# Softmax in a fused attention and experts kernel: row maxima and sums on VectorE, one exponential per half tile on ScalarE

## The chip, the cores and the metric

The kernel runs on one core of a Trainium2 chip. The metric is the device time of one execution in microseconds, the median of several runs. Before the change it is 347.43 us (three runs, 347.11 to 347.8).

## What is computed

Patches of 32 images are embedded, 77 text tokens are appended, and one block of windowed attention and one of routed experts follow, all in float32:

```python
h = _L0_tok_ref(x, W_lin, b_lin, class_token, position_embeddings)   # (32, 37, 256)
h = jnp.concatenate([h, txt], axis=1)                                # (32, 114, 256)
h = h + _L0_attn_ref(_layernorm(h, axis=-1), Wq, Wk, Wv, Wo)
h = h + _L0_ffn_ref(_layernorm(h, axis=-1), gate_w, expert_w)

# attention: only the first 64 tokens of each image form a window; 16 heads of 16
scores = jnp.einsum('bnqhd,bnkhd->bnhqk', q, k) / jnp.sqrt(dh)
attn = jax.nn.softmax(scores, axis=-1)
ctx = jnp.einsum('bnhqk,bnkhd->bnqhd', attn, v)
# experts: 8 of 256x256, the two with the largest logits, weighted by a softmax of the two
```

## The kernel before

The 64 window tokens of two images form a tile of 128 rows, so there are 16 window tiles; the other 50 tokens of each image make 13 tiles of rest rows. A stage (the code says superstep) works on four images: it does the softmax, values and output projection of two window tiles (t = 2s and 2s + 1), prepares embedding, norm, q, k and v of the next stage's two tiles, and runs the experts for three tiles (slots 0 to 2: one of rest rows and two older window tiles). There are eight stages: stage 0 is written out and stages 1 to 6 are a hardware loop, both from the same function `superstep`; the last stage has an order of its own, written by hand behind the loop, and the remaining expert tiles follow it.

Every engine has its own list of instructions, in an order written by hand, and waits for counted semaphores. Float32 products are made of three products of a high and a low part: ScalarE copies the rounded high part (`x_hi`), VectorE or GpSimd subtracts it to give the low part (`x_lo`).

TensorE's order in `superstep` (lines 1083 to 1140) interleaves the parts of attention with `experts(x, slot, c)`, c from 0 to 3: six matrix products into one of two banks (`XB[c % 2]`). VectorE (lines 818 to 865) takes each bank with two multiply-adds (line 670), and TensorE's next chunk into that bank waits for `chunk_used`.

The softmax of tile t: `scores` writes two half tiles of 128x512 (b = 0, 1) into `SP_`, the score bank; a half tile is 8 groups of 64 columns, and each group of each row is one softmax. `softmax_max` (VectorE, line 703) takes the negated maxima, `softmax_exp` (ScalarE, line 466) the exponentials with their sums, `transpose_prob` (TensorE, line 1015) transposes `prob` into the score bank, and `prob_hi` and `prob_lo` split it for `values`. `softmax_inverse` (VectorE, line 710) makes the reciprocals of the sums and `take_context` (line 720) multiplies by them.

The order around these steps on VectorE, in `superstep`:

- `softmax_max(2s)`, then `norm2_lo`, `take_embedding` (line 682) and the first expert pair;
- `softmax_inverse(2s)` (line 712), then an expert pair, `norm1_lo(s + 1, 0)` (line 700), an expert pair, `take_context(2s)`, `softmax_max(2s + 1)`, `norm1_lo(s + 1, 1)`;
- `softmax_inverse(2s + 1)`, then an expert pair (it needs the gate weights `wfull` from GpSimd), `norm2_lo` of the next tile (line 648), `take_context(2s + 1)`, `top_two`, `v_minus_first`, `context_lo` (line 732).

On TensorE, `transpose_norm2(x[2], 2)` (line 1118) stands behind a wait for `x1_lo_done` of both halves (line 1117), that is for `norm1_lo(s + 1, 1)`; `logits` of the next tile (line 1134) waits for `norm2_lo`, and `project_out` (line 1139) for `context_lo`.

Of the kernel before, what the change touches and what calls it, by code (L numbers as in the profile page):

```python
# [34 lines left out]
ALU = mybir.AluOpType  # L35
ACT = mybir.ActivationFunctionType
AX_X = mybir.AxisListType.X

P = 128
# [4 lines left out]
WIN = 64  # L44
# [17 lines left out]
def fusion_kernel(nc, xT, wlinT, embT, txt_win, rest, rest_last, wqkvo, gateT, expT, consts,  # L62
                  out_win, out_rest, out_rest_last):
    ctx = ExitStack()
    with ctx:
        def sb(name, shape, dt=F32):
            return ctx.enter_context(nc.sbuf_tensor(name, shape, dt))

        def bank(name, shape):
            return ctx.enter_context(nc.psum_tensor(name, shape, F32))  # L70

        def sem(name):
            return ctx.enter_context(nc.semaphore(name))
# [39 lines left out]
        neg_max = sb("neg_max", [P, 2, 8])  # L113
        prob = sb("prob", [P, 8, 2, WIN])
        ssum = sb("ssum", [P, 8, 2])
# [30 lines left out]
        SP_ = bank("score_bank", [P, 2, 512])  # L146
# [15 lines left out]
            norm1_ready x1T_done x1_hi_done x1_lo_done norm2_ready x2T_done x2_hi_done x2_lo_done  # L162
            q_done q_taken q_hi_done q_lo_done k_done k_taken k_hi_done k_lo0_done k_lo_done
            v_done v1_taken vr_ready v2_ready v3_ready
            score_done max_done exp_done inv_done pT_done pT_hi_done pT_lo_done pv_done attn_ready
            cT_done cT_hi_done cT_lo_done wo_done res_done
            logit_done logit_taken top_val index_done ex_done den_done index_float
            weight0_done weight1_done placed_done weights_ready
# [1 line left out]
        m = {n: sem(n) for n in names.split()}  # L170

        def wait(eng, name, value):

            if not (isinstance(value, int) and value <= 0):
                eng.wait_ge(m[name], value)

        def wait_apart(eng, name, value):


            if not isinstance(value, int):  # L180
                eng.wait_ge(m["consts_ready"], 1)
            wait(eng, name, value)
# [246 lines left out]
        def _(act):  # L429
# [36 lines left out]
            def softmax_exp(t, b):  # L466

                wait(act, "max_done", 2 * t + b + 1)
                for c in range(8):
                    i = act.activation(prob[:, c, b], SP_[:, b, WIN * c:WIN * (c + 1)], ACT.Exp,  # L470
                                       bias=neg_max[:, b, c:c + 1], accum_out=ssum[:, c, b:b + 1])
                if b == 1:
                    i.then_inc(m["exp_done"], 1)

# [94 lines left out]
            def superstep(s):  # L569
                norm2_hi(tile_no(s, 1), 1)  # L570
                softmax_exp(2 * s, 0)
                softmax_exp(2 * s, 1)
                gate_exp(tile_no(s, 1), 1)
                prob_hi(2 * s)
# [6 lines left out]
                norm1(s + 1, 1)  # L581
                norm1_hi(s + 1, 1)
                softmax_exp(2 * s + 1, 0)
                context_hi(2 * s)
                softmax_exp(2 * s + 1, 1)
# [49 lines left out]
        def _(dve):  # L635
# [67 lines left out]
            def softmax_max(t):  # L703

                for b in range(2):
                    wait(dve, "score_done", 2 * t + b + 1)
                    dve.tensor_reduce(neg_max[:, b], SP_[:, b].rearrange("p (c k) -> p c k", k=WIN), AX_X,  # L707
                                      ALU.max, negate=True).then_inc(m["max_done"], 1)

            def softmax_inverse(t):  # L710
                wait(dve, "exp_done", t + 1)
                dve.reciprocal(sinv[:], ssum[:]).then_inc(m["inv_done"], 1)

            def prob_lo(t):
# [103 lines left out]
            def superstep(s):  # L818
                x = [tile_no(s, n) for n in range(3)]
                acc = [rst_at(rest_of(s))] + [rst_at(2 + n) if first(s) else win_at(2 * s - 2 + n)  # L820
                                              for n in range(2)]
                softmax_max(2 * s)
                norm2_lo(x[1], 1)
                take_embedding(s + 1)
# [7 lines left out]
                prob_lo(2 * s)  # L832
                window_stats(s + 1, 1)
                softmax_inverse(2 * s)
                experts(x[0], 0, 3, acc[0])
                norm1_lo(s + 1, 0)
                experts(x[1], 1, 0, acc[1])
                take_context(2 * s)
                softmax_max(2 * s + 1)
                norm1_lo(s + 1, 1)  # L840
                experts(x[1], 1, 1, acc[1])
# [7 lines left out]
                prob_lo(2 * s + 1)  # L849
                experts(x[1], 1, 3, acc[1])  # L850
                softmax_inverse(2 * s + 1)
                experts(x[2], 2, 0, acc[2])
                if first(s):
# [15 lines left out]

            acc = [rst_at(rest_of(S_LAST)), win_at(T_A - 2), win_at(T_A - 1)]  # L870
            softmax_max(T_A)
            norm2_lo(X[1], 1)
            experts(X[0], 0, 0, acc[0])
# [4 lines left out]
            prob_lo(T_A)  # L878
            norm2_lo(X[2], 2)
            softmax_inverse(T_A)  # L880
            experts(X[1], 1, 0, acc[1])
            experts(X[1], 1, 1, acc[1])
# [369 lines left out]
```

## Time and profile before

| | |
|---|---|
| median of the runs | 347.43 us (347.11 to 347.8) |
| span of the profiled execution | 345.9 us |
| instructions | 7908 |
| TensorE, VectorE, ScalarE, GpSimd busy | 94%, 75%, 65%, 53% |
| one stage in the loop | 36.0 us |
| mean granted TensorE clock | 0.984 |

The busy times are those of one execution under the profiler, whose own time is the span in the table; the median is of runs without it. In the rows further down, an instruction's line is often that of a helper: line 437 is every copy of ScalarE, line 930 every split product of TensorE. `L` and a number is a line of the kernel. A row of a timeline gives the start in us from the span's start and the duration. Instructions of one engine can overlap a little at their ends, so that two of 0.69 us take 1.29. What stands in brackets is how long the engine was idle before the instruction, and what released it.

### The profile page before, as it was taken

The page shows a single profiled execution, that of the slowest core. Times are in us where ns is not written, and L with a number is a line of the kernel's source. Part 1 is how long each engine was busy: PE and PEld are TensorE (multiplying, and loading weights), DVE is VectorE, ACT ScalarE, POOL GpSimd, SP SyncE. Part 2 cuts the span into 40 slices and gives each one's busy share as a digit, 9 for nine tenths or more (in the row PEclk, how much of TensorE's full clock was granted, in tenths as well). Part 3 has the DMA queues.
Part 4 walks back from the last instruction along what each step waited for, and adds up shares of the span by engine and source line. Part 5 has one row for each costly group of instructions (what it writes and reads, how often), then busy time and mean ns, then how long its engine had stood idle before and what let it go on. Part 6 is the DMA issues. An engine that isn't in the chain of part 4 may idle for free.

```text
span 345.9 us, 7908 instructions
## 1 busy us (share of the span) xinstructions
PE 326.5 (94%) x2502; PEld 285.0 (82%) x2502; DVE 260.4 (75%) x665; ACT 226.1 (65%) x783; POOL 181.7 (53%) x372
## 2 busy tenths in 40 slices
PE   1669899999999999999999999999999999999995
PEld 1448878988998889888889898988898898887874
DVE  4476888877878686869686968686868778788775
ACT  1556768865697669765986499739974897672100
POOL 5477760797147914692368317750866066634140
PEclk9959999999999999999999999999999999999999
DMA  7960200001000100020001000200000000000000
GB/s 239 404 219 2 63 22 1 17 15 54 16 17 14 52 15 12 3 66 15 0 15 66 15 0 15 64 17 0 15 15 0 15 15 17 15 19 16 17 15 23
DMA packets 9168, 14.05 MB, mean 41 GB/s; under 512 B 1108, under 2 KB 6484, under 8 KB 8970
## 3 DMA queue, kind: packets, MB, share of 16 engines
q1 hardware_dynamic: 8432, 12.95, 11.1%
q10 hardware_dynamic: 720, 0.91, 0.8%
q8 instruction: 8, 0.13, 0.2%
q14 instruction: 8, 0.07, 0.1%
HBM read 10.11 MB, written 3.74 MB: 40 GB/s over the span
## 4 chain that ended last, share of the span: by engine, by line
PE 88%; ACT 3%; DVE 3%; POOL 2%; DMA 2%; issue 1%; SPq 0%; DVEq 0%; POOLq 0%
PE expert_bank L930 45%; PE proj_bank L930 10%; PE proj_bank L964 7%; PE score_bank L930 6%; PE value_bank L1030 5%; PE score_bank L1019 4%; PE small_bank L930 3%; PE small_bank L947 3%; PE norm_t_bank L936 2%; DMA wlin<-wlinT 2%; ACT prob L470 1%; PE small_bank L1038 1%; PE norm_t_bank L979 1%; PE small_bank L972 1%; DVE v_rest L749 1%; ACT v_bd L437 1%
## 5 line engine op out<-in xcount | busy, mean ns | idle before, releaser
L930 PE MATMUL expert_bank<-e_hi,x_hi 128*128 128x512 f32 x232 | 99.6, 429 | 1.5 <-DVE e_lo L793 1.5
L930 PE MATMUL expert_bank<-e_hi,x_lo 128*128 128x512 f32 x232 | 92.2, 398 | 0.0
L930 PE MATMUL expert_bank<-e_lo,x_hi 128*128 128x512 f32 x232 | 92.0, 397 | 0.0
L470 ACT ACTIVATE prob<-score_bank,neg_max 128x64 f32<-128x64 f32 x256 | 76.4, 352 | 4.7 <-DVE neg_max L707 4.6
L670 DVE SCALAR_TENSOR_TENSOR win<-expert_bank,wfull,win 128x256 f32 (+1 forms) x128 | 61.5, 480 | 9.8 <-PE expert_bank L930 3.5
L470 ACT ACTIVATION_READ_ACCUMULATOR prob<-score_bank,neg_max 128x1 f32 x256 | 63.0, 246 | 0.0
L670 DVE SCALAR_TENSOR_TENSOR rst<-expert_bank,wfull,rst 128x256 f32<-128x256 f32 (+1 forms) x104 | 49.6, 477 | 16.3 <-PE expert_bank L930 13.0
L309 POOL TENSOR_TENSOR ve<-mv,eps_col 128x1 f32<-128x1 f32 x32 | 7.2, 223 | 94.9 <-DVE mv L640 94.9
L930 PEld LDWEIGHTS expert_bank<-e_hi,x_lo 128*128 128x128 f32 x232 | 44.0, 189 | 10.7
L930 PEld LDWEIGHTS expert_bank<-e_hi,x_hi 128*128 128x128 f32 x232 | 44.1, 190 | 9.9 <-DVE e_lo L793 1.9
L930 PEld LDWEIGHTS expert_bank<-e_lo,x_hi 128*128 128x128 f32 x232 | 44.3, 191 | 5.9
L362 POOL TENSOR_TENSOR k_lo<-k_bd,k_hi 128x1024 fp32r<-128x1024 f32 x15 | 35.9, 2394 | 7.9 <-ACT k_hi L437 7.9
L437 ACT ACTIVATE x_hi<-norm_t_bank 128x256 fp32r<-128x256 f32 x45 | 17.9, 399 | 32.5 <-PE norm_t_bank L936 20.7
L964 PE MATMUL proj_bank<-xg,wlin 128*128 128x144 f32 x192 | 26.7, 299 | 7.1 <-DMA wlin<-wlinT 7.1
L964 PEld LDWEIGHTS proj_bank<-xg,wlin 128*128 128x128 f32 x192 | 25.5, 200 | 7.2 <-issue 7.0
L437 ACT ACTIVATE pT_hi<-score_bank 128x1024 f16<-128x1024 f32 x16 | 16.4, 1023 | 20.3 <-PE score_bank L1019 20.2
L440 ACT ACTIVATE norm<-win,shift,rstd 128x256 f32 (+1 forms) x32 | 18.7, 601 | 16.0 <-POOL shift L315 15.8
L348 POOL TENSOR_SCALAR wsel<-const,topf,wexp 128x8 f32<-128x8 f32 x58 | 22.8, 399 | 4.3 <-issue 3.0
L716 DVE TENSOR_TENSOR pT_lo<-score_bank,pT_hi 128x1024 f16<-128x1024 f32 x16 | 19.6, 1225 | 3.8 <-ACT pT_hi L437 3.4
L1030 PEld LDWEIGHTS value_bank<-v_bd,pT_hi 128*128 128x128 f16 x384 | 19.2, 98 | 2.6 <-issue 2.0
L357 POOL TENSOR_TENSOR q_lo<-q_bd,q_hi 128x512 fp32r<-128x512 f32 x16 | 20.6, 1287 | 0.9 <-ACT q_hi L437 0.3
L707 DVE TENSOR_REDUCE neg_max<-score_bank 128x8 f32<-128x512 f32 x32 | 20.6, 685 | 0.4
(102 smaller groups left out, 794.9 us busy)
## 6 DMA issues: line engine op xcount, KB each, us to landing
xg<-xT SPq DMA_DIRECT2D x8, 432.0 KB, 3.2
e_raw<-expT SPq DMA_DIRECT2D x4, 512.0 KB, 7.9
out_win<-win SPq DMA_DIRECT2D x16, 128.0 KB, 1.7
out_rest<-rst SPq DMA_DIRECT2D x12, 128.0 KB, 1.7
rst<-rest SPq DMA_DIRECT2D x1, 1280.0 KB, 11.4
wlin<-wlinT SPq DMA_DIRECT2D x2, 384.0 KB, 6.9
win<-txt_win SPq DMA_DIRECT2D x2, 378.0 KB
w_raw<-wqkvo ACTq DMA_DIRECT2D x1, 512.0 KB, 7.7
```

Of the source, the lines that this page charges most:

```text
L348: pool.tensor_scalar(wsel[:, slot, n], iota_e[:], topf[:, slot, n:n + 1], w, ALU.is_equal, ALU.mult).then_inc(m["placed_done"], 1)
L357: pool.tensor_tensor(pair(q_lo, j), pair(q_bd, j), pair(q_hi, j).bitcast(F32), ALU.subtract).then_inc(m["q_lo_done"], 1)
L362: pool.tensor_tensor(pair(k_lo, j), pair(k_bd, j), pair(k_hi, j).bitcast(F32), ALU.subtract).then_inc(m["k_lo_done"], 1)
L437: return act.activation(out, in_, ACT.Copy, **kw)
L440: return act.activation(out, src, ACT.Identity, scale=rstd[:, bass.ds(n, 1)], bias=shift[:, bass.ds(n, 1)])
L470: i = act.activation(prob[:, c, b], SP_[:, b, WIN * c:WIN * (c + 1)], ACT.Exp, bias=neg_max[:, b, c:c + 1], accum_out=ssum[:, c, b:b + 1])
L670: i = dve.scalar_tensor_tensor(out=acc, in0=XB[c % 2][:, D * n:D * (n + 1)], scalar=wfull[:, slot, e:e + 1], in1=acc, op0=ALU.mult, op1=AL ...
L707: dve.tensor_reduce(neg_max[:, b], SP_[:, b].rearrange("p (c k) -> p c k", k=WIN), AX_X, ALU.max, negate=True).then_inc(m["max_done"], 1)
L716: dve.tensor_tensor(pT_lo[:].rearrange("p c q -> p (c q)"), SP_[:].rearrange("p b n -> p (b n)"), pT_hi[:].rearrange("p c q -> p (c q)"), ...
L930: i = pe.matmul(out, lhs, rhs, start=(n == 1), stop=(n == 3 * len(terms)))
L964: i = pe.matmul(PR[:, GB * NPATCH * c:GB * NPATCH * (c + 1)], wlin[:, k, P * c:P * (c + 1)], xg[:, k], start=(k == 0), stop=(k == KF - 1))
L1030: i = pe.matmul(O_[:, c].rearrange("p b h d -> p (b h d)"), pr[:, c], v_bd[v][:, 8 * j + c].rearrange("p b d -> p (b d)"), start=(n == 0), ...
```

## The change

VectorE no longer gives only the negated maxima: a second instruction adds them to the scores and writes the difference to `prob`. The exponential of ScalarE then reads and writes `prob` in place, one instruction of 128x512 for a half tile, with no bias and no accumulator. The sums are made by VectorE in `softmax_inverse`, with one reduction over `prob` (128x1024) ahead of the reciprocal. Two semaphores are new: `max_part` orders the subtraction behind the maximum, `sum_done` the reciprocal behind the sums; both are waits of VectorE for its own previous instruction. `max_done`, for which ScalarE waits, is now given by the subtraction. Nothing is changed in the orders of the engines.

```diff
             def softmax_exp(t, b):
 
                 wait(act, "max_done", 2 * t + b + 1)
-                for c in range(8):
-                    i = act.activation(prob[:, c, b], SP_[:, b, WIN * c:WIN * (c + 1)], ACT.Exp,
-                                       bias=neg_max[:, b, c:c + 1], accum_out=ssum[:, c, b:b + 1])
+                i = act.activation(prob[:, :, b], prob[:, :, b], ACT.Exp)
                 if b == 1:
                     i.then_inc(m["exp_done"], 1)
 
@@ softmax_max, in the loop over b
                     wait(dve, "score_done", 2 * t + b + 1)
-                    dve.tensor_reduce(neg_max[:, b], SP_[:, b].rearrange("p (c k) -> p c k", k=WIN), AX_X,
-                                      ALU.max, negate=True).then_inc(m["max_done"], 1)
+                    score = SP_[:, b].rearrange("p (c k) -> p c k", k=WIN)
+                    dve.tensor_reduce(neg_max[:, b], score, AX_X, ALU.max,
+                                      negate=True).then_inc(m["max_part"], 1)
+                    wait(dve, "max_part", 2 * t + b + 1)
+                    dve.tensor_tensor(prob[:, :, b], score,
+                                      neg_max[:, b].unsqueeze(2).to_broadcast([P, 8, WIN]),
+                                      ALU.add).then_inc(m["max_done"], 1)
 
             def softmax_inverse(t):
                 wait(dve, "exp_done", t + 1)
+                dve.reduce_sum(ssum[:], prob[:], AX_X).then_inc(m["sum_done"], 1)
+                wait_apart(dve, "sum_done", t + 1)
                 dve.reciprocal(sinv[:], ssum[:]).then_inc(m["inv_done"], 1)
```

## Rows read from the trace of the kernel before

**Rows 1.** page, part 1 (engines' busy time) and part 4 (the chain that ended last).

```profile
PE 326.5 (94%) x2502; PEld 285.0 (82%) x2502; DVE 260.4 (75%) x665; ACT 226.1 (65%) x783; POOL 181.7 (53%) x372
...
PE 88%; ACT 3%; DVE 3%; POOL 2%; DMA 2%; issue 1%; SPq 0%; DVEq 0%; POOLq 0%
```

**Rows 2.** waits view, engine PE: engine line waited for: us in total, times, longest us.

```profile
PE norm_t_bank L979 <- ACT norm L440: 2.7, 2, 2.2
```

**Rows 3.** windows view, one loop body: length, busy (count) of PE, PEld, DVE, ACT, POOL, PEclk.

```profile
215.00:251.00 36.00, 36.00 (x296) 32.02 (x296) 27.57 (x71) 26.69 (x96) 19.56 (x40) 1.00 0.07 23
```

**Rows 4.** lines view by shape, ScalarE: group xcount | busy us, mean ns | idle before.

```profile
L470 ACT ACTIVATE prob<-score_bank,neg_max 128x64 f32<-128x64 f32 x256 | 76.4, 352 | 4.7 <-DVE neg_max L707 4.6
...
L470 ACT ACTIVATION_READ_ACCUMULATOR prob<-score_bank,neg_max 128x1 f32 x256 | 63.0, 246 | 0.0
...
L437 ACT ACTIVATE q_hi<-q_bd 128x512 fp32r<-128x512 f32 x16 | 10.0, 627 | 0.2
```

**Rows 5.** lines view by shape, VectorE.

```profile
L707 DVE TENSOR_REDUCE neg_max<-score_bank 128x8 f32<-128x512 f32 x32 | 20.6, 685 | 0.4
...
L716 DVE TENSOR_TENSOR pT_lo<-score_bank,pT_hi 128x1024 f16<-128x1024 f32 x16 | 19.6, 1225 | 3.8 <-ACT pT_hi L437 3.4
```

**Rows 6.** timeline, VectorE, one loop body: start us, us, instruction [idle before <-releaser].

```profile
218.94 1.29 DVE L707 TENSOR_REDUCE neg_max<-score_bank 128x8 f32<-128x512 f32 x2
...
222.04 0.46 DVE L682 TENSOR_TENSOR hT<-proj_bank,patch_add 128x288 f32<-128x288 f32 x1 [1.49 <-PE proj_bank L964]
...
230.80 0.22 DVE L712 RECIPROCAL sinv<-ssum 128x16 f32<-128x16 f32 x1
...
235.23 0.42 DVE L700 TENSOR_TENSOR x_lo<-norm_t_bank,x_hi 128x256 fp32r<-128x256 f32 x1
...
245.59 1.00 DVE L670 SCALAR_TENSOR_TENSOR win<-expert_bank,wfull,win 128x256 f32 x2 [0.54 <-POOL wfull L351]
...
246.68 0.42 DVE L648 TENSOR_TENSOR x_lo<-norm_t_bank,x_hi 128x256 fp32r<-128x256 f32 x1
...
250.32 0.42 DVE L732 TENSOR_TENSOR cT_lo<-small_bank,cT_hi 128x256 fp32r<-128x256 f32 x1
```

**Rows 7.** timeline, TensorE, the same loop body.

```profile
236.72 0.38 PE L936 MATMUL norm_t_bank<-const,norm 128*128 128x128 f32 x2
...
247.44 0.17 PE L947 MATMUL small_bank<-g_split,x_hi 128*128 128x16 f32 x1
...
250.91 0.28 PE L930 MATMUL small_bank<-w_hi,cT_hi 128*128 128x256 f32 x1
```

**Rows 8.** timeline, VectorE and TensorE: TensorE taking up work after a VectorE result.

```profile
34.48 1.22 DVE L812 TENSOR_TENSOR k_lo<-k_bd,k_hi 128x1024 fp32r<-128x1024 f32 x1
...
35.84 0.36 PE L930 MATMUL score_bank<-k_hi,q_hi 128*128 128x256 f32 x1 [1.02 <-DVE k_lo L812]
```

**Rows 9.** view of line L793 and timeline of GpSimd, the weight split before the loop.

```profile
L793 DVE TENSOR_TENSOR e_lo<-e_raw,e_hi x2: 1220/1740/2260, 19.0 to 23.2; 128x1024 fp32r<-128x1024 f32 x2
...
17.65 2.50 POOL L387 TENSOR_TENSOR e_lo<-e_raw,e_hi 128x512 fp32r<-128x512 f32 x2
```

**Rows 10.** timeline, VectorE then TensorE, the written-out stage behind the loop.

```profile
291.94 0.41 DVE L648 TENSOR_TENSOR x_lo<-norm_t_bank,x_hi 128x256 fp32r<-128x256 f32 x1
...
305.12 0.17 DVE L654 TENSOR_REDUCE logit<-small_bank 128x8 f32<-128x16 f32 x1
...
314.18 0.41 DVE L648 TENSOR_TENSOR x_lo<-norm_t_bank,x_hi 128x256 fp32r<-128x256 f32 x1
...
293.98 0.48 PE L930 MATMUL expert_bank<-e_hi,x_hi 128*128 128x512 f32 x1
...
305.50 0.38 PE L1038 MATMUL small_bank<-const,attn 128*128 128x128 f32 x2
...
315.43 0.17 PE L947 MATMUL small_bank<-g_split,x_hi 128*128 128x16 f32 x1
```

**Rows 11.** windows view, before the loop: columns as in group 3.

```profile
18.00:20.00 2.00, 0.69 (x2) 0.29 (x2) 1.37 (x2) 1.70 (x4) 2.00 (x2) 0.50 1.03 333
```

More of the change, by code:

```diff
@@ L164, in fusion_kernel @@
             v_done v1_taken vr_ready v2_ready v3_ready
-            score_done max_done exp_done inv_done pT_done pT_hi_done pT_lo_done pv_done attn_ready
+            score_done max_part max_done exp_done sum_done inv_done pT_done pT_hi_done pT_lo_done pv_done attn_ready
             cT_done cT_hi_done cT_lo_done wo_done res_done
```

## The prediction

> **What bounds the kernel now.** I read the page's busy times and its chain first. TensorE is busy 94% of the span and is 88% of the chain that ended last; VectorE is busy 75%, ScalarE 65% [rows 1]. The windows view then shows one loop body (36.0 us, 32 batches in groups of 4, so eight stages, of which seven are loop bodies and the last is written out behind the loop): TensorE busy all 36.0 us at granted clock 1.00, VectorE 27.6, ScalarE 26.7 [rows 3]. So inside the loop nothing but TensorE sets the pace, and time that ScalarE gives back is worth nothing there. What decides is whether the work that VectorE receives fits between the points at which TensorE takes a result of VectorE. VectorE has 8.4 us free in a body, but its queue is in order, so not the sum counts but where the free time lies. For that I read the timelines of both engines in one body [rows 6, 7].
>
> **What is removed.** Per half of a tile, eight exponentials with their accumulator reads. Their records overlap (352 + 246 ns each, 256 times [rows 4]); the sixteen of a tile occupy ScalarE for some 4.7 us. In their place stand two exponentials of 128x512, each about 0.63 us by the copy of the same shape and source [rows 4]. ScalarE gains about 3.4 us a tile, 55 us over 16 tiles. All of it lies beside TensorE's work but in one place: in the first stage TensorE waited for a normalised tile twice in the whole run, 2.7 us in total, 2.2 of it before the loop; the other 0.5 us is the one wait that comes through these exponentials [rows 2]. That is all there is to gain, and I leave it inside the range.
>
> **What is added, on VectorE.**
> - The subtraction, 128x512 from PSUM and SBUF. The maximum over the same shape and bank takes 0.69 us, and half of the 1.23 of a subtraction of 128x1024 from the same bank would be 0.61 [rows 5]; I take 0.69. It also waits for the maximum in front of it, so the two no longer overlap at their ends. Two maxima took 1.29 us [rows 6]; two pairs take about 4 x 0.69 less the one overlap that is left, 2.7. Added: 1.4 us a tile.
> - The row sums over 128x1024: 1.22 us by the 1024-wide rows [rows 5, 8], and a wait of some 0.1 before the reciprocal. Added: 1.3 us a tile. A reduction of this length from SBUF is not in the trace. Its bounds are 0.6, half the row, if such a reduction runs twice as fast, and 2.26, the slowest 1024-wide VectorE instruction [rows 9]; the maximum runs at the ordinary rate, so I take 1.22.
> - For the subtraction the same two bounds are 0.34 and 1.13, half of each.
>
> Together 2.7 us a tile and 5.4 us a body. 27.6 + 5.4 = 33.0 of 36.0 us: it fits by the sum. Of a maximum, a sum and an exponential no DMA, SP or GpSimd instruction is moved.
>
> **Where it lands.** I shift VectorE's rows of one body. A result of VectorE is taken up by TensorE 0.15 us after its end: 34.48 + 1.22 = 35.70, TensorE at 35.84 [rows 8].
> - First tile's maxima, 218.94: 1.4 us later. Behind them stands the embedding addition, before which VectorE idled 1.49 us [rows 6]. Hidden, by 0.1 us.
> - First tile's row sums, at the reciprocal at 230.80: 1.3 us later. Queued behind it are an expert pair, x1_lo of the first half, another pair, the context and then the second tile's maxima, without a pause, so the 1.4 of the second maxima comes on top: 2.7 us. The next in the queue is the second half's x1_lo, at 235.23, done at 235.65 [rows 6]; it now ends at 238.35 and TensorE may go on at 238.5. TensorE has this wait ahead of the transpose at 236.72 [rows 7]. Stall: 1.8 us. This is the largest term. After it VectorE catches up: it had been ready early for the norm, residual and logit results that follow.
> - Second tile's row sums: +1.3, of which 0.54 falls into the wait for the gate weights at 245.59. Then x2_lo, at 246.68, ends 0.75 late at 247.85, TensorE goes on at 248.0 and not 247.44: stall 0.55. The context's low part, at 250.32, ends at 251.5, TensorE goes on at 251.65 and not 250.91: 0.2 more [rows 6, 7]. VectorE enters the next body about as late as TensorE, so nothing is carried.
>
> A body: 1.8 + 0.55 + 0.2 = 2.55 us. The first stage has the same order with a few statistics more and its walk gives the same within 0.2. Seven: 17.9 us.
>
> The written-out stage has other neighbours. (a) The first maxima have no embedding behind them. x2_lo, at 291.94, moves to 293.35; the first expert pair behind it then runs from 293.7 to 294.7, and TensorE's third chunk, which needs that bank, goes from 293.98 to 294.85: 0.9. (b) Row sums and second maxima both precede the reduction at 305.12, which ends 2.6 later, at 307.9; the context transpose at 305.50 waits for it until 308.05: 2.55. (c) The last row sums: x2_lo at 314.18 ends 1.3 later, 315.9, TensorE at 316.05 and not 315.43: 0.6, and 0.35 more at the last context's low part, an estimate by the same lateness [rows 10]. Stage: 4.4.
>
> Sum: 17.9 + 4.4 = 22.3 us. The profiled execution has a span of 345.9, the median of the runs is 347.4, 1.5 above it; I add to the median and keep that 1.5: 369.7.
>
> **A rule weighed.** A VectorE subtraction of 128x1024 took 2.26 us in one of its two executions and 1.22 in the other; the slow one began while GpSimd subtracted two tiles from SBUF [rows 9]. In the loop GpSimd works 19.6 of 36 us [rows 3], so the new instructions will often run beside it. The Trainium skill (SBUF — State Buffer, Who interferes with whom) says that a VectorE instruction contends with GpSimd's reads only with two SBUF inputs or in a two-port mode, and that a reduction never does on this chip; the subtraction here reads one input from PSUM. By that rule the sum stays 22.3. By the row taken bare, with 1.0 more for each reduction, the stall of a body grows by about 2 us and the time is 384.
>
> **Rivals.**
> 1. Slower, but by less: the new instructions are cheaper than I take them, or VectorE's order leaves more slack. With both at 0.3 less than my prices (the sum at 0.9, the pair 0.3 a tile cheaper), the large stall becomes 1.2 and the others 0.25, 10 for the loop, 2.5 at the end: 360. Against it: the maximum's rate.
> 2. Not slower: the mechanism is that the additions fall wholly into VectorE's 8.4 free microseconds. It decides if the second x1_lo ends by 236.57, so if no more than 0.9 us is added between 230.80 and 235.23, where I count 2.7. Then only the 0.5 us wait of the first stage goes [rows 2], and the time is 347.4 - 0.5 = 346.9, or 347.4 if another wait takes its place. It needs both additions at a third of the rows' price.
> 3. Contention with GpSimd: 384, as above.
> 4. TensorE's pauses bring its clock down. It was granted 0.50 (1.2 GHz) at 18 to 20 us, after a stretch in which it mostly waited [rows 11], and 1.00 (2.4 GHz) in the loop. A pause of 1.8 us in 38 of otherwise full work is far from that stretch, which is why I hold it unlikely; if 10 us of each of eight stages ran at half speed, 5 us each, it would be 410.
>
> **How the numbers follow.** A measurement of this kernel can tell about 0.2% (0.7 us) from no change. Chances: forecast (362 to 378) 0.66, rival 1 (350 to 362) 0.16, contention or other stalls that I missed (above 378) 0.09, clock 0.04, not slower 0.05, split into 0.02 faster and 0.03 same. The range takes in rival 1 from 357 on, and reaches 381 for an overlooked stall: it leaves out the dear ends of the two unknown prices, the clock, and not slower, together less than 2 in 10.
>
> **What would show it.** In the profile after: the subtraction and the sum near 0.69 and 1.22 us; TensorE waits in the loop for x_lo of line 700's kind, 1.8 us each and seven of them, which don't exist before; smaller ones for x_lo of the second norm and for cT_lo; granted clock 1.00; GpSimd's and VectorE's other durations as before; ScalarE's busy time down by a third or more, with no effect. The prediction is wrong if the long waits are not there (price or order misjudged), if the new instructions are much longer beside GpSimd, or if the first maxima, which I count as hidden with 0.1 us to spare, delay the embedding: each 0.5 us there costs 4 us over the run.

## The result, and the profile after

| | before | after |
|---|---|---|
| median of the runs | 347.62 us (347.11 to 348.13, 4 runs) | 367.02 us (366.09 to 367.36, 4 runs) |
| span of the profiled execution | 345.9 us | 365.4 us |
| instructions | 7908 | 7488 |

The ratio is 1.0542, with a 95% interval of 1.0516 to 1.0568: slower by 19.4 us, where I had forecast 22.3 (369.7 us, range 357 to 381).

The page of the kernel after: busy times, and the chain that ended last.

```profile
PE 332.0 (91%) x2502; PEld 285.1 (78%) x2502; DVE 298.3 (82%) x713; ACT 171.5 (47%) x303; POOL 182.2 (50%) x372
...
PE 58%; DVE 25%; issue 9%; ACT 3%; DMA 2%; POOL 1%; DVEq 0%; SPq 0%
```

Against [rows 1], ScalarE lost 55 us of busy time and VectorE gained 38. TensorE did the same work, but its share of the chain fell from 88% to 58%, and VectorE's rose from 3% to 25%: the chain now runs through the new instructions.

TensorE's waits (us in total, times, the longest). The first is new and the largest: seven times, once in each stage of `superstep`. The second is what remains of [rows 2]: the 0.5 us wait is gone and the one before the loop, 2.2 us, stands. The third and fourth are new too, in the last stage and for the x_lo of the second norm.

```profile
PE norm_t_bank L941 <- DVE x_lo L698: 9.2, 7, 1.3
...
PE norm_t_bank L984 <- ACT norm L440: 2.2, 1, 2.2
...
PE small_bank L1043 <- DVE logit L652: 2.2, 1, 2.2
...
PE small_bank L952 <- DVE x_lo L646: 1.5, 5, 0.4
```

The lines view of VectorE and of ScalarE: 709 is the subtraction, 706 the maximum, 721 the low part of the transposed probabilities, 715 the row sums, 469 the exponential.

```profile
L709 DVE TENSOR_TENSOR prob<-score_bank,neg_max 128x512 f32<-128x512 f32 x32 | 22.1, 692 | 1.1
...
L706 DVE TENSOR_REDUCE neg_max<-score_bank 128x8 f32<-128x512 f32 x32 | 21.9, 685 | 0.4
...
L721 DVE TENSOR_TENSOR pT_lo<-score_bank,pT_hi 128x1024 f16<-128x1024 f32 x16 | 19.6, 1225 | 3.4 <-ACT pT_hi L437 3.2
...
L715 DVE TENSOR_REDUCE ssum<-prob 128x16 f32<-128x1024 f32 x16 | 19.2, 1199 | 0.0
```

```profile
L469 ACT ACTIVATE prob<-prob 128x512 f32<-128x512 f32 x32 | 20.2, 630 | 33.3 <-DVE prob L709 33.3
```

The prices of the forecast hold: subtraction 0.69 us, sums 1.20 (1.22 taken), exponential 0.63, and the old instructions are as long as in [rows 5]. ScalarE's exponentials are down from some 75 us of occupied time (16 tiles of 4.7) to 20.

VectorE in one body of the loop (starts and durations in us), which answers to [rows 6].

```profile
229.20 0.69 DVE L706 TENSOR_REDUCE neg_max<-score_bank 128x8 f32<-128x512 f32 x1
...
231.25 0.69 DVE L709 TENSOR_TENSOR prob<-score_bank,neg_max 128x512 f32<-128x512 f32 x1
...
232.31 0.46 DVE L680 TENSOR_TENSOR hT<-proj_bank,patch_add 128x288 f32<-128x288 f32 x1
...
233.83 1.00 DVE L668 SCALAR_TENSOR_TENSOR rst<-expert_bank,wfull,rst 128x256 f32 x2 [1.07 <-PE expert_bank L935]
...
241.07 1.19 DVE L715 TENSOR_REDUCE ssum<-prob 128x16 f32<-128x1024 f32 x1
...
242.36 0.25 DVE L717 RECIPROCAL sinv<-ssum 128x16 f32<-128x16 f32 x1
...
243.40 0.41 DVE L698 TENSOR_TENSOR x_lo<-norm_t_bank,x_hi 128x256 fp32r<-128x256 f32 x1
...
245.54 0.69 DVE L706 TENSOR_REDUCE neg_max<-score_bank 128x8 f32<-128x512 f32 x1
...
248.19 0.41 DVE L698 TENSOR_TENSOR x_lo<-norm_t_bank,x_hi 128x256 fp32r<-128x256 f32 x1
...
256.73 1.21 DVE L715 TENSOR_REDUCE ssum<-prob 128x16 f32<-128x1024 f32 x1
...
258.30 1.00 DVE L668 SCALAR_TENSOR_TENSOR win<-expert_bank,wfull,win 128x256 f32 x2
...
259.22 0.42 DVE L646 TENSOR_TENSOR x_lo<-norm_t_bank,x_hi 128x256 fp32r<-128x256 f32 x1
...
262.58 0.42 DVE L737 TENSOR_TENSOR cT_lo<-small_bank,cT_hi 128x256 fp32r<-128x256 f32 x1
```

TensorE in the same body, which answers to [rows 7]. The first row is the embedding at the body's start; the embedding of the next begins at 267.12.

```profile
229.17 3.11 PE L969 MATMUL proj_bank<-xg,wlin 128*128 128x144 f32 x24
...
243.94 0.43 PE L984 MATMUL norm_t_bank<-const,norm 128*128 128x128 f32 x2
...
248.74 0.43 PE L941 MATMUL norm_t_bank<-const,norm 128*128 128x128 f32 x2 [1.33 <-DVE x_lo L698]
...
259.79 0.25 PE L952 MATMUL small_bank<-g_split,x_hi 128*128 128x16 f32 x1
...
263.33 0.28 PE L935 MATMUL small_bank<-w_hi,cT_hi 128*128 128x256 f32 x1
```

The body is 267.12 - 229.17 = 37.95 us long. The first maxima with their subtractions run from 229.20, and the embedding addition behind them starts at 232.31, with TensorE's result only just there; the expert pair (two multiply-adds) behind it waits 1.07 us, as it did before: the first 1.4 us are hidden. From the sums at 241.07 to the x_lo at 248.19 VectorE never pauses. It ends at 248.60, and TensorE goes on at 248.74 after 1.33 us of idleness in the record. The second sums, at 256.73, put the expert pair at 258.30, the x_lo at 259.22 and cT_lo at 262.58; TensorE's logits follow at 259.79, its output projection at 263.33. A smaller delay stands ahead of the large one: the first half's x_lo, at 243.40, ends at 243.81, and TensorE's transpose behind it starts 14.77 us after the start of the body (243.94), where it started 14.58 us after it before (233.48, in a body from 218.90).

### The profile page after: what moved, and what is told of

It is laid out like the page before. It is cut to its first block, busy times and chain, and to the rows that moved or that the text cites. A ratio compares the mean times of both kernels' runs of the same rounds, so it can differ in the third digit from the quotient of the medians.

```text
span 365.4 us, 7488 instructions
## 1 busy us (share of the span) xinstructions
PE 332.0 (91%) x2502; PEld 285.1 (78%) x2502; DVE 298.3 (82%) x713; ACT 171.5 (47%) x303; POOL 182.2 (50%) x372
## 4 chain that ended last, share of the span: by engine, by line
PE 58%; DVE 25%; issue 9%; ACT 3%; DMA 2%; POOL 1%; DVEq 0%; SPq 0%
PE expert_bank L935 29%; PE proj_bank L935 7%; PE proj_bank L969 6%; PE score_bank L1024 4%; DVE neg_max L706 4%; DVE ssum L715 4%; PE small_bank L935 3%; DVE win L668 3%; ACT pT_hi L437 3%; PE small_bank L952 3%; DMA wlin<-wlinT 2%; PE score_bank L935 2%; DVE attn L731 2%; DVE rst L668 2%; DVE x_lo L698 2%
## 5 line engine op out<-in xcount | busy, mean ns | idle before, releaser
L469 ACT ACTIVATE prob<-prob 128x512 f32<-128x512 f32 x32 | 20.2, 630 | 33.3 <-DVE prob L709 33.3
L969 PE MATMUL proj_bank<-xg,wlin 128*128 128x144 f32 x192 | 27.5, 303 | 7.5 <-DMA wlin<-wlinT 7.5
L463 ACT ACTIVATE wexp<-top 128x1 f32<-128x1 f32 x29 | 8.4, 289 | 32.9 <-DVE top L655 32.9
L709 DVE TENSOR_TENSOR prob<-score_bank,neg_max 128x512 f32<-128x512 f32 x32 | 22.1, 692 | 1.1
L706 DVE TENSOR_REDUCE neg_max<-score_bank 128x8 f32<-128x512 f32 x32 | 21.9, 685 | 0.4
L338 POOL TENSOR_TENSOR wexp<-wexp,eps_col 128x1 f32<-128x1 f32 x29 | 6.4, 222 | 31.1 <-ACT wexp L463 31.0
```

Of the source, the lines that this page charges most:

```text
L469: i = act.activation(prob[:, :, b], prob[:, :, b], ACT.Exp)
L706: dve.tensor_reduce(neg_max[:, b], score, AX_X, ALU.max, negate=True).then_inc(m["max_part"], 1)
L709: dve.tensor_tensor(prob[:, :, b], score, neg_max[:, b].unsqueeze(2).to_broadcast([P, 8, WIN]), ALU.add).then_inc(m["max_done"], 1)
L969: i = pe.matmul(PR[:, GB * NPATCH * c:GB * NPATCH * (c + 1)], wlin[:, k, P * c:P * (c + 1)], xg[:, k], start=(k == 0), stop=(k == KF - 1))
```

## Where the 19.4 us are

One stage is the distance between the starts of two embeddings on TensorE. The table gives the mean of the five inner ones; they spread by at most 0.13 us in a kernel, and in the reordered ones (e9, e11 to e13) by 0.14 to 0.4. The last part runs from the embedding of the seventh stage, at 254.86 before and 267.12 after, to the end of VectorE's last instruction; it holds one more body, the last stage and the expert tiles behind it. "Before" was timed anew beside each group of kernels; each ratio is against its own.

| kernel | median us | ratio (95%) | first stage | stage in the loop | last part |
|---|---|---|---|---|---|
| before | 347.3 to 347.9 | | 37.50 | 35.96 | 88.62 |
| after | 367.02 | 1.0542 (1.0516 to 1.0568) | 39.59 | 37.96 | 95.85 |
| e7 ScalarE's relief alone | 347.1 | 0.9995 (0.9977 to 1.0013) | 36.79 | 35.96 | 88.58 |
| e1 subtraction alone | 352.18 | 1.0139 (1.0107 to 1.0172) | 37.56 | 36.39 | 91.00 |
| e2 sums alone | 354.28 | 1.0182 (1.0141 to 1.0223) | 37.66 | 36.63 | 90.86 |
| e3 x_lo first | 363.75 | 1.0478 (1.0414 to 1.0543) | 39.21 | 37.53 | 94.00 |
| e4 early sums | 359.83 | 1.0344 (1.0310 to 1.0378) | 39.05 | 36.78 | 94.68 |
| e5 extra sum, early | 365.51 | 1.0528 (1.0500 to 1.0556) | 40.06 | 37.92 | 94.35 |
| e6 extra sum, late | 373.64 | 1.0766 (1.0740 to 1.0793) | 40.60 | 39.06 | 95.44 |
| e9 reordered | 356.27 | 1.0249 (1.0234 to 1.0265) | 38.90 | 36.48 | 92.67 |
| e10 last stage | 363.98 | 1.0489 (1.0462 to 1.0515) | 39.66 | 37.90 | 92.96 |
| e11 before, reordered | 378.35 | 1.0876 (1.0854 to 1.0898) | 43.34 | 39.16 | 97.38 |
| e12 split sums | 350.57 | 1.0094 (1.0070 to 1.0119) | 38.08 | 35.83 | 91.18 |
| e13 mixed | 347.90 | 1.0002 (0.9980 to 1.0024) | 38.06 | 35.86 | 88.71 |

The stages are those of one profile each. In these profiles the first stage's embedding starts anywhere between 36.6 and 39.1 us, so whole times scatter by a microsecond or more for reasons ahead of the stages; the stages in the loop don't. Of the 19.5 us between the spans of before and after, 0.2 is that start, 2.1 the first stage, 10.0 the five inner ones, and 7.2 the last part, which holds one more body (2.0) and the last stage, 5.2.

The last part less one body is 52.7 us before, 57.9 in the kernel after and in e4, and 56.4 to 56.5 in e3, e5 and e6. These five have the same last stage. In the profiles of the first two TensorE's clock fell in it, in those of the other three it did not. So of the 5.2 us some 1.4 are the lowered clock, and 3.8 are what the added work costs at the full clock.

## Experiments

My theory is that of place: VectorE's work costs where its queue has no pause ahead of a result that TensorE needs, and nothing elsewhere. The rival is that of load: 5.4 us more a body on an engine that was busy for 27.6 of 36.0 cost something in proportion to the work, wherever it stands.

**Relief alone.** Part of the softmax is left out: the maximum isn't subtracted, and a constant stands for the sums.

```diff
-                for c in range(8):
-                    i = act.activation(prob[:, c, b], SP_[:, b, WIN * c:WIN * (c + 1)], ACT.Exp,
-                                       bias=neg_max[:, b, c:c + 1], accum_out=ssum[:, c, b:b + 1])
+                i = act.activation(prob[:, :, b], SP_[:, b].rearrange("p (c k) -> p c k", k=WIN),
+                                   ACT.Exp, scale=1e-3)
```

> The kernel before with ScalarE's relief alone: one exponential of 128x512 from the score bank, scaled by 0.001 and without maximum; the row sums are left out (a constant stands in their place) and VectorE gets nothing new. What ScalarE's time is worth: I expected only the 0.5 us wait of the first stage to go, 346.9 us. If ScalarE's 55 us mattered in the loop, the time would be several us below the kernel before.

```profile
L469 ACT ACTIVATE prob<-score_bank 128x512 f32<-128x512 f32 x32 | 18.9, 596 | 5.0 <-DVE neg_max L706 4.9
```

(Lines view, ScalarE, of this kernel.) The exponentials are about as short as in the kernel after (0.60 and 0.63 us), and ScalarE is busy 170.0 us where it was 226.1. The loop's stage is 35.96 us, the same as before to the hundredth; the first stage is 0.7 us shorter. The ratio, 0.9995 with an interval from 0.9977, can't tell a gain. What the change takes off ScalarE is worth nothing in the loop by itself.

**The subtraction alone and the sums alone.**

```diff
 # e1, against the kernel after: in softmax_exp
-                i = act.activation(prob[:, :, b], prob[:, :, b], ACT.Exp)
+                for c in range(8):
+                    i = act.activation(prob[:, c, b], prob[:, c, b], ACT.Exp, accum_out=ssum[:, c, b:b + 1])
 # and in softmax_inverse
-                dve.reduce_sum(ssum[:], prob[:], AX_X).then_inc(m["sum_done"], 1)
-                wait_apart(dve, "sum_done", t + 1)
```

> Only the subtraction is moved to VectorE; ScalarE keeps its eight exponentials of 128x64 with accumulator, now on prob. Theory of place: in a body the second x1_lo is late by 1.4 us alone, done at 37.05 instead of 35.65 on the scale of the body before, TensorE taken up 0.15 later, 0.5 us after the point where it wants it (36.72); seven times 0.5 = 3.5 us, and 1.7 in the last stage (x2_lo and the first bank 0.4, the context transpose 1.25): 352.7 us. Theory of load (VectorE's added work costs in proportion, wherever it stands): 2.8 of the 5.4 us that a body got are left, so 19.4 x 0.52 = 10 us: 357.6. Together with the sums alone the theory of place gives less than the whole change costs, the theory of load exactly as much.

```diff
 # e2, against the kernel before: in softmax_exp
-                                       bias=neg_max[:, b, c:c + 1], accum_out=ssum[:, c, b:b + 1])
+                                       bias=neg_max[:, b, c:c + 1])
 # and in softmax_inverse
+                dve.reduce_sum(ssum[:], prob[:], AX_X).then_inc(m["sum_done"], 1)
+                wait_apart(dve, "sum_done", t + 1)
```

> Only the row sums are moved to VectorE; ScalarE keeps eight exponentials of 128x64 with the maxima as bias, without accumulator. Theory of place: the second x1_lo is late by 1.3 us, 0.4 of it beyond its slack, and x2_lo by what the wait for the gate weights doesn't hide, 0.2: seven times 0.6 = 4.2, and 1.5 in the last stage: 353.3 us. Theory of load: 2.6 of 5.4 us are left, 19.4 x 0.48 = 9.3: 356.9.

Measured were 352.2 and 354.3 us; place had said 352.7 and 353.3, load 357.6 and 356.9. The stages leave out the scatter ahead of the loop, which in e2's profile alone was 1.5 us: 0.43 and 0.67 us more than before, where place had said 0.5 and 0.6. Their last stages cost 2.0 and 1.6 us, for 1.7 and 1.5. In the loop the two are together 1.1 us a body, and both at once cost 2.0. That is what slack does: each addition alone hides behind the 0.9 us which the second x_lo had to spare, both together can use it only once. Load in proportion would have given the same sum either way.

**x_lo ahead of the maxima.**

```diff
-                softmax_max(2 * s + 1)
                 norm1_lo(s + 1, 1)
+                softmax_max(2 * s + 1)
```

> The changed kernel, in the superstep function norm1_lo(s+1, 1) ahead of softmax_max(2s+1) on VectorE. If the wait of TensorE for this x1_lo is the cost by itself, it goes: 1.8 us in each of seven stages, 12.6 us, 354.4 us. Theory of place, taken further: behind the maxima stand an expert pair and the context's low part, which TensorE wants 1.6 us after x1_lo; they stay as late as before, so a new wait of 1.4 us for cT_lo (line 737) takes the place of the 1.8: 364 us, and the waits view shows cT_lo in seven places. Theory of load: unchanged, 367.

TensorE's waits of this kernel:

```profile
PE small_bank L935 <- DVE cT_lo L737: 6.7, 8, 0.9
```

The largest wait of the kernel after is gone, and only 0.43 us of its 1.8 are won; 363.75 us, for 364 expected. The wait for cT_lo has taken its place, in eight places, one of which it had before; 0.9 us each, where I had expected 1.4. Taking away the wait at which the time shows doesn't take away the cause; the maxima still stand ahead of something that is due.

**The first sums earlier.**

```diff
                 take_embedding(s + 1)
+                softmax_inverse(2 * s)
...
                 window_stats(s + 1, 1)
-                softmax_inverse(2 * s)
```

> The changed kernel, in the superstep function softmax_inverse(2s) directly behind take_embedding(s+1), where VectorE was idle for 1.07 us and 0.34 us before its next two waits; the same work at another place. Theory of place: these 1.3 us are hidden there and no longer stand before x1_lo, so the large stall falls from 1.8 to 0.5 us: 7 x 1.3 = 9 us less, 358 us, last stage unchanged. Theory of load: no change, 367.

359.83 us, for 358 expected: 1.18 us less in a stage of the loop (1.3 expected), but only 0.54 in the first stage. The same instructions are now between two waits that VectorE had anyway. Load had said 367.

**One and the same extra instruction at two places.**

```diff
 # e5: behind the embedding addition
                 take_embedding(s + 1)
+                dve.reduce_sum(spare[:], w_raw[:, 0:2].rearrange("p a b (c k) -> p (a b c) k", k=WIN), AX_X)
 # e6: instead ahead of the first sums
+                dve.reduce_sum(spare[:], w_raw[:, 0:2].rearrange("p a b (c k) -> p (a b c) k", k=WIN), AX_X)
                 softmax_inverse(2 * s)
```

> The changed kernel with one more row sum of 128x1024 (over weights that lie in SBUF, into a spare tile, waiting for nothing) on VectorE in each of seven stages, directly behind take_embedding(s+1). Theory of place: VectorE was idle 1.07 us and 0.34 us behind this point, so 1.1 to 1.2 us more are hidden: 367 us, at most 1 us more. Theory of load: 1.2 of 5.4 us on top, 19.4 x 0.2 = 4 us: 371, the same as with the sum at the later place.

> The same extra row sum, but ahead of softmax_inverse(2s), where from here to the second x1_lo VectorE has no pause. Theory of place: each of seven stages is longer by its whole 1.1 to 1.2 us, 8 us: 375 us, and the longest wait of TensorE is still for x_lo of line 698's kind. Theory of load: 371, as at the early place.

VectorE in a body of e5; the extra sum is line 831:

```profile
231.85 0.46 DVE L681 TENSOR_TENSOR hT<-proj_bank,patch_add 128x288 f32<-128x288 f32 x1
...
232.22 1.21 DVE L831 TENSOR_REDUCE spare<-w_raw 128x16 f32<-128x1024 f32 x1
...
233.36 1.00 DVE L669 SCALAR_TENSOR_TENSOR rst<-expert_bank,wfull,rst 128x256 f32 x2
```

TensorE's waits of e6:

```profile
PE norm_t_bank L986 <- DVE x_lo L699: 9.6, 8, 1.7
...
PE norm_t_bank L943 <- DVE x_lo L699: 9.3, 7, 1.4
```

1.2 us more on VectorE cost nothing in a stage of the loop at the early place (37.92 us against 37.96; 0.5 in the first stage, whose pause there had been used up) and 1.10 us at the late one. In e5 the 1.07 us ahead of the expert pair are filled and no more. In e6 there is even a second wait, for the first half's x_lo (line 986), 1.1 us or so in each stage; the 1.7 is one wait ahead of the stages that every kernel has. In the kernel after this x_lo was 0.2 us late, so nothing was left to hide more. This is the sharpest contrast between the theories: load wanted both at 371, place 367 and 375, and they are 365.5 and 373.6. That e5 comes out 1.5 us below the kernel after is no gain by the added sum: in its profile the last stage kept the full clock, and the first embedding started 0.8 us earlier.

**Another order on VectorE, with all of the work.** The last stage is changed likewise.

```diff
                 take_embedding(s + 1)
+                softmax_inverse(2 * s)                 # was behind window_stats(s + 1, 1)
...
-                softmax_max(2 * s + 1)
                 norm1_lo(s + 1, 1)
+                softmax_max(2 * s + 1, [0])
                 experts(x[1], 1, 1, acc[1])
                 context_lo(2 * s)
+                softmax_max(2 * s + 1, [1])
                 experts(x[1], 1, 2, acc[1])
...
+                norm2_lo(tile_no(s + 1, 0), 0)
                 experts(x[2], 2, 0, acc[2])
-                norm2_lo(tile_no(s + 1, 0), 0)
...
-                v_minus_first(s + 1)
+                v_minus_first(s + 1, [0])
                 context_lo(2 * s + 1)
                 experts(x[2], 2, 1, acc[2])
+                v_minus_first(s + 1, [1])
```

> The changed kernel with all of its work, and another order on VectorE: the first row sums behind the embedding addition; the second x1_lo ahead of the second tile's maxima, the two halves of these apart, with an expert pair and the context's low part between them; x2_lo of the next tile ahead of the expert pair; the last context's low part ahead of half of the v rest; in the last stage the halves apart likewise, top_two and context ahead of the second tile's maxima, and the last row sums behind x2_lo. Theory of place: each of VectorE's results is then in time for TensorE within some 0.1 us, the body is 36.0 to 36.3 us, the last stage costs about 1 us, and no pause is long enough to bring the clock down: 349 us (347.5 to 351). Theory of load: 367.

356.3 us, not 349: a miss of mine by 7 us. Its first new wait on TensorE:

```profile
PE small_bank L981 <- DVE logit L652: 3.8, 7, 0.6
```

The early sums, with their wait and the reciprocal, are 1.45 us where 1.07 were free, and behind them stands top_two, for whose sum TensorE waits 0.55 us a stage before it may write the same bank. I had walked the expert pair's slack there and not top_two's. The rest of the miss is larger: the first stage is 1.4 us above before, and the last stage costs 3.5 us where I had expected 1.

**The last stage alone.** The kernel after, with its order in the loop; the row sums are two instructions, one for each half, everywhere. The last stage's order, in short: halves of the maxima apart, top_two and one half ahead of the context, the last sums behind x_lo.

```diff
-            softmax_max(T_B)
+            top_two(X[2], 2)
+            softmax_max(T_B, [0])
             take_context(T_A)
-            top_two(X[2], 2)
             experts(X[1], 1, 2, acc[1])
             context_lo(T_A)
+            softmax_max(T_B, [1])
...
-            softmax_inverse(T_B)
             experts(X[2], 2, 1, acc[2])
             top_two(Y[0], 0)
             norm2_lo(Y[1], 1)
+            softmax_sum(T_B, 0)
+            softmax_sum(T_B, 1)
+            softmax_inverse(T_B)
```

> The changed kernel with the order of before in the loop, and a new one in the last stage alone: the halves of the maxima apart, top_two and one half ahead of the context, an expert pair and the context's low part between the halves, the last row sums behind x2_lo. The row sums are two instructions, one for each half, everywhere (some 0.1 us more for each tile). Theory of place: the last stage cost 5.2 us in the profile of the changed kernel, 2.2 us of it one pause and some 1.4 the lowered clock behind it; with the new order it costs 0.5 to 1 us: 363 us, the body as in the changed kernel (38.0 us), granted clock never below 1.00 after 40 us.

363.98 us, a microsecond over the expectation. The last part is 92.96 us for 95.85, so 2.9 us are won, with the body as it was (37.90). The long pause is gone, and the clock is granted in full to the end, which is 1.4 us of the gain. The last stage still costs 2.4 us, where I had expected 0.5 to 1.

**Control: the new order on the kernel before.** The moves of e9, with the kernel before's softmax: `softmax_max` takes the maxima alone, `softmax_inverse` the reciprocals.

```diff
                 take_embedding(s + 1)
+                softmax_inverse(2 * s)
...
                 norm1_lo(s + 1, 1)
+                softmax_max(2 * s + 1, [0])
                 experts(x[1], 1, 1, acc[1])
                 context_lo(2 * s)
+                softmax_max(2 * s + 1, [1])
```

> The kernel before, work unchanged, with VectorE in the order of e9_reordered in the loop and the last stage. A control: does the order by itself cost or bring anything where VectorE has 8.4 us free in a body. Theory of place: the body stays at 36.0 us, since TensorE has no pause there to lose and every moved instruction has slack; but softmax_inverse(2s) now waits behind the embedding addition for ScalarE's sixteen exponentials, which end at 224.5 where it would start at 222.5: VectorE stands 2 us, less the 1.1 it idled, so up to 0.9 us a body: 348 to 354 us.

378.35 us, 24 us above what I had allowed as the worst. VectorE's waits of this kernel, and TensorE's largest:

```profile
DVE sinv L712 <- ACT prob L470: 19.6, 7, 3.9
...
DVE cT_lo L732 <- ACT cT_hi L437: 17.6, 15, 3.0
...
PE small_bank L976 <- DVE logit L654: 10.8, 7, 2.8
```

VectorE now stands some 2.6 us a stage in front of its reciprocal (3.9 in the first), since ScalarE's sixteen short exponentials are not done, and TensorE waits for the logits' sum behind it. VectorE stands again at the context's low part, which is now between the two halves. I had counted the first of these, too low, and not that ScalarE's copy for the context also waits behind its exponentials. The first stage, 43.34 us, has a further cause: TensorE paused 2.78 us in it, and its granted clock was 0.51 in the 3.1 us behind. So the relief of ScalarE is worth nothing in the loop in the order of before, but it is what makes the other order possible: the same order costs 3.2 us a stage in the loop with eight short exponentials a half tile and 0.5 with one long one.

**The sums in halves.** The order of e9 in the loop and of e10 in the last stage, but each row sum of a tile is two instructions, and in the loop they stand in two pauses. Against e9:

```diff
                 take_embedding(s + 1)
-                softmax_inverse(2 * s)
+                softmax_sum(2 * s, 0)
                 experts(x[0], 0, 0, acc[0])
                 top_two(x[1], 1)
+                softmax_sum(2 * s, 1)
...
+                softmax_inverse(2 * s)                 # the reciprocals alone
                 take_context(2 * s)
```

> e9_reordered with what its profile left: there TensorE waited 0.55 us a body for the logits' sum, which the early row sums delayed, and some 3.5 us in the last stage. Here the row sums of a tile are one instruction for each half: in the loop the first half behind the embedding addition (1.07 us idle), the second behind top_two (0.34 us idle, then slack), reciprocals ahead of the context; the last stage has the order of e10_last_stage. Theory of place: body 36.0 to 36.2, last stage 0.5 to 1 us: 349 us (348 to 351). Theory of load: 367.

350.57 us, within the 348 to 351 expected. The windows view of one body (columns as in [rows 3]), and two of TensorE's waits:

```profile
183.54:219.39 35.85, 35.85 (x296) 31.83 (x295) 32.25 (x79) 19.45 (x36) 19.53 (x39) 1.00 0.07 23
```

```profile
PE expert_bank L948 <- DVE win L667: 0.9, 1, 0.9
...
PE small_bank L1056 <- DVE attn L732: 0.8, 1, 0.8
```

VectorE is busy 32.25 us in this body, as in the kernel after (32.3), and 4.7 more than before [rows 3], and TensorE has no pause. The stage is 35.83 us, no longer than before's 35.96. With all of the work in place, the change costs the loop nothing. That settles place against load in the loop. The kernel as a whole is still 0.9% slower than before (interval 0.7 to 1.2): the first stage costs 0.6 us and the last 2.7, with the two waits above in it, where I had expected 0.5 to 1. That the time came out as forecast is in part luck, since the body was shorter than the 36.0 to 36.2 expected. The softmax of before in exactly this order was not run; e11 has it in that of e9.

**The new softmax in the loop, the old one in the last stage.** This is e12 with softmax, exponentials and order of the kernel before in the last stage.

```diff
-            softmax_exp(T_A, 0)
-            softmax_exp(T_A, 1)
+            softmax_exp_old(T_A, 0)                # eight exponentials with bias and accumulator
+            softmax_exp_old(T_A, 1)
...
-            softmax_max(T_A, [0])
+            softmax_max_old(T_A)                   # the maxima alone
...
-            softmax_sum(T_A, 1)
-            softmax_inverse(T_A)
+            softmax_inverse_old(T_A)               # the reciprocals alone
```

> The kernel of e12_split_sums in the first stage and the loop (the changed softmax with its own order), and in the last stage the softmax and the order of the kernel before: eight exponentials with accumulator, nothing added on VectorE. In e12_split_sums the body was no longer than before, and from the last embedding to the end it took 2.6 us more than before. Theory of place: these 2.6 us go and all that is left is the first stage's 0.5 us: 348 us, 347.3 to 348.6, as good as the kernel before. A version clearly below both isn't to be had so, since TensorE has no free time in the body. Theory of load: still near 365.

347.90 us, ratio 1.0002 (0.9980 to 1.0024): the kernel before, no better. The first stage is 0.6 us longer than before and the loop's stages 0.1 shorter. The new softmax, in its own order, costs nothing here and wins nothing, as expected: TensorE has no free time in the body of either.

## Why the prediction was right, and where it was off

- **What bounds, and what the relief is worth.** Held. e7 shows that some 55 us off ScalarE change no stage of the loop.
- **The prices.** Held within 0.03 us each, with nothing slower beside GpSimd: the sums take 1.185 to 1.210 us in all of their 16 executions and the subtraction 0.690 to 0.693, while GpSimd works half of the time. By the rule that I weighed (the Trainium skill, SBUF — State Buffer, Who interferes with whom) neither could contend; these times agree, and the rival of 384 us falls.
- **The first maxima hidden, with 0.1 us to spare.** Held in the loop. In the first stage they are not quite: there the x_lo of the second norm stands right behind them, and TensorE waits 0.32 us for it (at 42.65); the embedding addition and the expert pair then follow at once, where the pair had 0.6 us of idle time ahead of it before.
- **The large stall of 1.8 us.** Held. From the start of the body to the transpose TensorE took 236.72 - 218.90 = 17.82 us before and 248.74 - 229.17 = 19.57 after: 1.75. The last 1.5 of it stand ahead of this transpose, where the record shows the 1.33 us wait; 0.2 had come earlier, at the first half's x_lo, which the walk had moved by the row sums and not held against TensorE. That it comes from what stands ahead of x_lo, sums and maxima together, is shown by e1, e2, e4 and e6; that another wait stood right behind it, which I had not said, by e3.
- **The small stalls, 0.55 + 0.2.** This is the term that was mis-sized. From the transpose to the logits TensorE took 10.72 us before and 11.05 after: 0.33 and not 0.55. x_lo before had stood waiting for ScalarE's copy behind the expert pair, and after overlaps its end; the 0.75 us of lateness that I carried to it were 0.52. To the output projection it is 14.19 against 14.59, 0.4 in all, but to the next embedding 18.14 against 18.38, only 0.24: 0.16 come back in the last expert chunk. What it waited for before I have not shown. So the small stalls of a body are 0.24 us where the sum had 0.75, and the body costs 2.0 where it had 2.55. Over the seven that is 14.1 us for 17.9: 3.8 too much, more than the whole miss of 2.9.
- **The last stage, 4.4.** It cost 5.2. TensorE's rows of the kernel after, in the last stage:

```profile
304.99 0.48 PE L935 MATMUL expert_bank<-e_hi,x_hi 128*128 128x512 f32 x1
...
309.02 0.50 PE L935 MATMUL expert_bank<-e_hi,x_hi 128*128 128x512 f32 x1 [0.24 <-DVE rst L668]
...
322.92 0.69 PE L1043 MATMUL small_bank<-const,attn 128*128 128x128 f32 x2 [2.19 <-DVE logit L652]
...
334.85 0.25 PE L952 MATMUL small_bank<-g_split,x_hi 128*128 128x16 f32 x1 [0.39 <-DVE x_lo L646]
...
336.78 0.38 PE L1043 MATMUL small_bank<-const,attn 128*128 128x128 f32 x2
```

And the two of the kernel before that [rows 10] leave out:

```profile
290.74 0.48 PE L930 MATMUL expert_bank<-e_hi,x_hi 128*128 128x512 f32 x1
...
317.29 0.38 PE L1038 MATMUL small_bank<-const,attn 128*128 128x128 f32 x2
```

From the first chunk to the third it is 3.24 us before and 4.03 after: 0.8, for 0.9 forecast. From there to the context transpose it is 11.52 and 13.90: 2.4, for 2.55. From there to the logits it is 9.93 and 11.93: 2.0 for 0.6 forecast, but 10.56 in e5, whose clock held (322.34 to 332.90), so 0.6 by the order. From there to the last context's transpose it is 1.86 and 1.93: 0.1, where I had added 0.35 by estimate. The steps of the forecast are there, a little smaller than I took them. What made the stage dearer is the clock, which I had put at 0.04 and only as a rival: it fell once, behind the long pause. The windows view of the kernel after, in the last stage (columns as in [rows 3]):

```profile
315.00:320.00 5.00, 5.00 (x67) 4.54 (x66) 4.82 (x11) 0.88 (x3) 0.00 (x0) 1.00 0.00 0
...
322.00:323.00 1.00, 0.08 (x1) 0.09 (x2) 0.90 (x4) 0.00 (x0) 0.00 (x0) 0.95 0.00 0
...
323.00:326.00 3.00, 3.00 (x9) 2.43 (x10) 1.50 (x6) 1.20 (x3) 2.03 (x7) 0.50 0.02 5
```

Granted 1.00 (2.4 GHz) up to 320 us, then a pause of 2.2 us, and 0.50 (1.2 GHz) from 323 to 326; the chunk of six products there took 2.56 us for the usual 1.41. In the loop the pauses of 1.3 us never lowered it. These 1.4 us bring the total nearer to the forecast by luck: without them the time would have been some 18 us above before, and the miss over 4.
- **Rival 1** (350 to 362) has its part in the small stalls, where the order left more slack than I had walked; that the new instructions would be cheaper, by which its 360 us were worked out, did not come true. **Rival 2**, not slower, did not come true in this order, but e12 shows its mechanism in another: the 8.4 free microseconds of a body do hold the 5.4 (4.7 of busy time and the waits between the new instructions), if they are laid where the pauses are.

The first stage of e7, 0.7 us shorter, and the vanished 0.5 us wait of [rows 2] in the kernel after show the one gain that I had seen. In the kernel after it is more than used up.

## What to carry to other kernels

Before work is moved to an engine with free time, find the free time in its queue: which instruction it sits in front of, and how long the results behind it may be late. The share of busy time said that 5.4 us fit into 8.4; placed by the order of before they cost 2.0 us a stage in the loop, placed by the pauses nothing. In the last stage no order that I tried hid all of the work. And a relief is worth what the relieved engine holds up, which was nothing in the loop here; don't pay for it with the queue of an engine that the bounding one waits for.

## What the runs showed of the hardware

A pause of TensorE of 2.19 us, in front of which it had worked without a break for several microseconds, was followed by some 3.3 us at granted clock 0.50 in the profile of the kernel after and by a lowered clock in e4's, and by none in those of e3, e5 and e6, where the same pause stands: it doesn't happen each time. In e11's profile the clock fell likewise in the first stage, behind a pause of 2.78 us (granted 0.51 from 47.4 to 50.5 us), and in the last stage, about a microsecond behind one of 2.00 (0.50 from 337.8 to 341.0). A pair of a short exponential (128x64) and its accumulator read occupies ScalarE for 0.29 us, though the records say 352 and 246 ns; sixteen pairs took 4.7 us, so summing the records, 9.6 us a tile, would overstate the relief more than twofold (8.3 us a tile for 3.4). And an exponential of 128x512 from SBUF took 0.63 us, from PSUM 0.60.
